# Placing the heads of the row loops at a block boundary of instruction memory, in a two-layer row attention kernel

## The chip, the cores and the metric

The kernel runs on one core of a Trainium2 chip. The metric is the device time of one execution in microseconds. The core's engines are TensorE (PE, with its weight loads shown apart as PEld), VectorE (DVE), ScalarE (ACT), GpSimd (POOL) and SyncE (SP), which here only issues transfers. Each has an instruction stream of its own, and they meet through semaphores.

## The reference

An activation x of 128 rows x 256 tokens x 256 channels goes through two residual attention layers. Everything is float32.

```python
x = x + L0(group_norm(x))      # L0: row attention, 8 heads of 32, layer norm, pair bias, sigmoid gate
x = x + L1(group_norm(x))      # L1: row attention, 4 heads of 64, keys within 16 tokens of the query
# inside a layer, for each of the 128 rows (256 tokens):
#   q, k, v = x @ w;  p = softmax(q k^T + bias);  out = (p v) [* gate] @ w_out
```

The group norm needs statistics of the whole activation, so a layer starts only when the one before it is done with all rows.

## The kernel before

The program has three stages. A first stage (to about 190 us) reads x once for the statistics and builds the pair bias. Then comes layer 0, row by row, and then layer 1, row by row. A projection is three float32r products of split operands; a row's probabilities are transposed by TensorE (L493 in layer 0, L601 in layer 1) into the bank `turn`, from which ScalarE copies the even heads (L692) and VectorE the odd ones (L879) to `probT`.

Nothing schedules this: the order on each engine is written by hand. For each layer and each engine a function `body(m)` issues what that engine does while row m is in the middle of its work (parts of rows m-1, m+1 and m+2 are in it too). The helper `over_rows` calls it: rows up to 3 are written out straight, the next 120 rows run in a hardware loop of 30 passes whose body holds 4 rows (`UNROLL`), and the last 4 rows and what trails them are written out straight again. It is called once a layer on each of the five engines, ten times in all. Each engine loops by itself, with its own counter and its own branch back; there is no barrier at the end of a pass.

So a layer-0 pass is 4 rows on every engine. The built program holds this many instructions in the loop's body (register operations, waits and reads of an accumulator included, each weight load of TensorE counted as one):

| engine | layer 0 body | layer 1 body |
|---|---|---|
| PE | 1391 | 850 |
| DVE | 384 | 194 |
| ACT | 293 | 152 |
| POOL | 128 | 68 |
| SP | 41 | 26 |

Lines that the text speaks of, in layer 0: on VectorE the sum's reciprocal L874 (the first work of a pass), the row minimum over scores and bias L868 (a compute instruction and a read of its accumulator), the copy `turn_copy(7)` L879 (the last work of a pass) and the residual L856 (two instructions a row, so its starts count the rows); on ScalarE the exponential L686, the gate L737 (last of a pass) and the copy L692 (first of a pass); on TensorE the projections L453 and L462 and the transposes L493.

Of the kernel before, what the change touches and what calls it, by code (L numbers as in the profile page):

```python
# [29 lines left out]
ROWS, TOK, CH = 128, 256, 256  # L30
# [22 lines left out]
UNROLL = 4  # L53
# [38 lines left out]
def over_rows(eng, before, after, body):  # L92

    for m in range(-before, UNROLL):
        body(Row(None, m))
    with eng.Fori(0, ROWS // UNROLL - 2) as i:
        for k in range(UNROLL):
            body(Row(i, UNROLL + k))
    for m in range(ROWS - UNROLL, ROWS + after):
        body(Row(None, m))  # L100
# [11 lines left out]
def conv_preact_kernel(nc, xT, x_nat, pairT, w0_d, wf0_d, pair_w, vec0, w1_d, wf1_d, vec1, bv1, ident_d, group_d, band_d, x1T, outT):  # L112
# [5 lines left out]
    with ExitStack() as ctx:  # L118
# [167 lines left out]
        def _(sp):  # L286
# [18 lines left out]
            def rows(n, of, to):  # L305
                def body(m):
                    if (m + -1).exists:

                        wait(sp, y_done[n], m.times(CB))
                        apart(sp, sp_passed)  # L310
                        sp.dma_start(to[:, :, (m + -1).tokens()], y_sb[:, (m.base - 1) % 2]
                                     ).then_inc(y_out[n][(m.base - 1) % 2], 16)
                    if (m + 3).exists and (m.loop is not None or m.base + 3 < ROWS):
                        slot = (m.base + 3) % XSLOTS
                        sp.dma_start(x_sb[:, slot], of[:, :, (m + 3).tokens()]).then_inc(x_in[n][slot], 16)
                        if n == 0:

                            wait(sp, g_done[0], (m + 3).times(1, -1))
                            apart(sp, sp_passed)
                            sp.dma_start(x_tok[:, (m.base + 3) % 2], x_tok_v[:, bass.ds((m + 3).times(TB), TB), :]  # L320
                                         ).then_inc(x_tok_in[(m.base + 3) % 2], 16)

                over_rows(sp, 3, 1, body)
                for s in range(2):
                    sp.wait_ge(y_out[n][s], 16 * ROWS // 2)
# [6 lines left out]
        def _(pool):  # L332
# [13 lines left out]
            def body0(m):  # L346
# [31 lines left out]
                if nxt.exists:  # L378
                    norms(nxt, 0)

            over_rows(pool, 2, 0, body0)

            pool.wait_ge(turn_ps[0][1], PAIRS0 * ROWS)
# [3 lines left out]
            def body1(m):  # L387
                for s in range(HP):
# [11 lines left out]
                    if r.exists:  # L400
                        wait(pool, inv_done[1], r.times(HP, g + 1))
                        apart(pool, pool_passed)
                        for a in range(2):
                            for ib in range(TB):
                                w = prob1[:, r.base % 2, g, a, ib, ib * (TOK - WIN):ib * (TOK - WIN) + WIN]
                                pool.tensor_scalar(w, w, row_inv1[:, r.base % 2, g, a, ib:ib + 1], 1.0,  # L406
                                                   ALU.mult, ALU.mult).then_inc(norm_done[1], 1)

            over_rows(pool, 2, 0, body1)


# [665 lines left out]
```

## Time and profile before

| what | value |
|---|---|
| median of 3 runs | 4012.89 us (4010.4 to 4018.56) |
| profiled execution: time / span | 4010.42 us / 4008.6 us |
| TensorE busy | 3623.4 us, 90% |
| VectorE busy | 3105.6 us, 77% |
| ScalarE busy | 2594.9 us, 65% |
| GpSimd busy | 2002.3 us, 50% |
| mean granted TensorE clock | 0.963 |

Times in the trace are microseconds from the start of the span. In an instruction row the name on the left of the arrow is what is written and the right one what is read; "idle before" is how long the engine sat still, and the name behind it what ended that. "issue" there means that nothing which the profile shows was waited for. [...]

### The profile page before, as it was taken

The page shows a single profiled execution, that of the slowest core. Times are in us where ns is not written, and L with a number is a line of the kernel's source. Part 1 is how long each engine was busy: PE and PEld are TensorE (multiplying, and loading weights), DVE is VectorE, ACT ScalarE, POOL GpSimd, SP SyncE. Part 2 cuts the span into 40 slices and gives each one's busy share as a digit, 9 for nine tenths or more (in the row PEclk, how much of TensorE's full clock was granted, in tenths as well). Part 3 has the DMA queues.
Part 4 walks back from the last instruction along what each step waited for, and adds up shares of the span by engine and source line. Part 5 has one row for each costly group of instructions (what it writes and reads, how often), then busy time and mean ns, then how long its engine had stood idle before and what let it go on. Part 6 is the DMA issues. An engine that isn't in the chain of part 4 may idle for free.

```text
span 4008.6 us, 120698 instructions
## 1 busy us (share of the span) xinstructions
PE 3623.4 (90%) x36234; PEld 3067.0 (77%) x36234; DVE 3105.6 (77%) x11357; ACT 2594.9 (65%) x8615; POOL 2002.3 (50%) x3722
## 2 busy tenths in 40 slices
PE   4479989989899898998989989799999999999999
PEld 1167777777777777777777777688888888888887
DVE  4578888888888888888888888566666666667666
ACT  1067777777777777777777778355555555555554
POOL 0056666666666666666666666233333333333333
PEclk7689999999999999999999999899999999999999
DMA  9901111111111111111111111111111111111111
GB/s 356 355 30 44 48 40 48 48 40 48 40 48 48 40 48 40 48 48 40 48 40 48 46 41 38 32 48 47 47 47 42 47 47 47 47 45 44 47 47 43
DMA packets 189176, 239.59 MB, mean 60 GB/s; under 512 B 11824, under 2 KB 176176, under 8 KB 184752
## 3 DMA queue, kind: packets, MB, share of 16 engines
q1 hardware_dynamic: 184368, 204.17, 16.1%
q10 hardware_dynamic: 4608, 33.56, 2.2%
q14 instruction: 172, 1.41, 0.1%
q8 instruction: 28, 0.46, 0.0%
HBM read 170.57 MB, written 67.11 MB: 59 GB/s over the span
## 4 chain that ended last, share of the span: by engine, by line
PE 49%; DVE 19%; issue 16%; POOL 5%; ACT 5%; DMA 3%; DVEq 2%; ACTq 0%; SPq 0%; POOLq 0%
PE work L453 21%; PE work L462 7%; PE turn L493 6%; PE turn L601 5%; PE mix L614 4%; ACT prob L686 4%; DMA x_chunk<-xT 3%; PE score L480 3%; POOL prob L354 3%; PE score L584 3%; DVE prob L868 2%; DVE probT L879 2%; DVE att L999 2%; DVE kT L920 2%; DVE gstat L948 1%
## 5 line engine op out<-in xcount | busy, mean ns | idle before, releaser
L354 POOL TENSOR_SCALAR prob<-prob,row_inv 128x256 f32<-128x256 f32 x2048 | 1054.4, 533 | 807.9 <-DVE row_inv L874 799.7
L453 PE MATMUL work<-src,w 128*128 128x256 f32 x7680 | 1075.6, 289 | 39.8 <-DVE y_sb L856 29.4
L686 ACT ACTIVATE prob<-prob,row_min 128x256 f32<-128x256 f32 x2048 | 1023.4, 504 | 124.2 <-DVE row_min L868 124.1
L453 PEld LDWEIGHTS work<-src,w 128*128 128x128 f32 x7680 | 946.4, 189 | 161.7 <-issue 84.3
L868 DVE CUSTOM_DVE_ANT_0 prob<-score,neg_bias 128x256 f32<-128x256 f32 x2048 | 755.7, 420 | 130.0 <-PE score L480 86.3
L493 PE MATMUL turn<-ident,prob 128*128 128x128 f32 x4096 | 640.3, 280 | 135.1 <-DVE probT L879 130.0
L406 POOL TENSOR_SCALAR prob<-prob,row_inv 128x160 f32<-128x160 f32 x1024 | 390.7, 400 | 667.5 <-DVE row_inv L992 667.5
L748 ACT ACTIVATE prob<-prob,row_min 128x160 f32<-128x160 f32 x1024 | 426.6, 418 | 436.6 <-DVE row_min L971 436.6
L493 PEld LDWEIGHTS turn<-ident,prob 128*128 128x128 f32 x4096 | 471.5, 143 | 183.1 <-issue 108.3
L692 ACT COPY probT<-turn 128x512 f32<-128x512 f32 x512 | 299.4, 585 | 357.8 <-PE turn L493 357.8
L462 PE MATMUL work<-w,src 128*128 128x256 f32 x3072 | 456.9, 302 | 0.0
L453 PE MATMUL work<-att,wf 128*128 128x256 f32 x3072 | 431.9, 290 | 18.7 <-DVE att L905 2.2
L462 PEld LDWEIGHTS work<-w,src 128*128 128x128 f32 x3072 | 408.5, 204 | 28.7 <-issue 28.3
L453 PEld LDWEIGHTS work<-att,wf 128*128 128x128 f32 x3072 | 382.0, 190 | 39.2 <-DVE att L999 36.6
L879 DVE COPY probT<-turn 128x512 f32<-128x512 f32 x512 | 350.7, 685 | 54.9 <-PE turn L493 39.9
L686 ACT ACTIVATION_READ_ACCUMULATOR prob<-prob,row_min 128x1 f32 x2048 | 393.0, 192 | 0.0
L971 DVE CUSTOM_DVE_ANT_0 prob<-score,band 128x160 f32<-128x160 f32 x1024 | 269.7, 320 | 68.2 <-PE score L584 68.1
L601 PE MATMUL turn<-ident,prob 128*128 128x128 f32 x2048 | 307.7, 273 | 1.5 <-issue 1.5
L1004 DVE COPY probT<-turn 128x320 f32<-128x320 f32 x256 | 124.6, 487 | 214.1 <-PE turn L601 214.1
L480 PE MATMUL score<-kT,nqT 32*128 32x256 f32 x6144 | 251.2, 293 | 42.4 <-DVE kT L920 39.7
L505 PE MATMUL mix<-probT,v_sb 128*32 128x256 f32 x4096 | 274.2, 385 | 0.9 <-DVE probT L879 0.9
L395 POOL TENSOR_SCALAR g_tok<-x_sb,gn_scale,gn_shift 128x256 f32<-128x256 f32 x256 | 140.0, 554 | 266.5 <-DMA x_sb<-x1T 266.0
(86 smaller groups left out, 5242.2 us busy)
## 6 DMA issues: line engine op xcount, KB each, us to landing
pair_chunk<-pairT ACTq DMA_DIRECT2D x32, 1024.0 KB, 7.5
x_chunk<-xT SPq DMA_DIRECT2D x32, 1024.0 KB, 8.2
x_sb<-xT SPq DMA_DIRECT2D x128, 256.0 KB, 3.3
x_tok<-x_nat SPq DMA_DIRECT2D x128, 256.0 KB, 3.3
x1T<-y_sb SPq DMA_DIRECT2D x128, 256.0 KB, 2.2
x_sb<-x1T SPq DMA_DIRECT2D x128, 256.0 KB, 2.9
outT<-y_sb SPq DMA_DIRECT2D x128, 256.0 KB, 2.2
prob<-w_d SPq DMA_DIRECT2D x1, 1024.0 KB, 8.2
```

Source lines behind the costliest of these rows:

```text
L354: pool.tensor_scalar(prob[:, h, ib], prob[:, h, ib], row_inv[:, h, ib:ib + 1], 1.0, ALU.mult, ALU.mult).then_inc(norm_done[0], 1)
L406: pool.tensor_scalar(w, w, row_inv1[:, r.base % 2, g, a, ib:ib + 1], 1.0, ALU.mult, ALU.mult).then_inc(norm_done[1], 1)
L453: ins = pe.matmul(out[:, cb], w[:, of_w, kb, cols + cb * P:cols + (cb + 1) * P], x[:, of_x, kb], start=n == 0, stop=n == len(terms) - 1)
L462: ins = pe.matmul(out[:, tb], x[:, of_x, kb, tb * P:(tb + 1) * P], w[:, of_w, kb, cols:cols + CH], start=n == 0, stop=n == len(terms) - 1)
L480: ins = pe.matmul(score[:, h, ib], nqT[q, r.base % 2, of_q, hg, ib * P:(ib + 1) * P], kT[q, r.base % 2, of_k, hg], start=n == 0, stop=n == ...
L493: ins = pe.transpose(turn[:, jb * TOK + ib * P:jb * TOK + (ib + 1) * P], prob[:, h, ib, jb * P:(jb + 1) * P], ident[:])
L601: ins = pe.transpose(turn[:, n * P:(n + 1) * P], prob1[:, m.base % 2, g, a, ib, jb * P:(jb + 1) * P], ident[:])
L686: act.activation(prob[:, h, ib], prob[:, h, ib], ACT.Exp, bias=row_min[:, h, ib:ib + 1], scale=-1.0, accum_out=row_sum[:, h, ib:ib + 1]).t ...
L692: act.copy(probT[:, h // HPG, h % HPG].rearrange("p b t -> p (b t)"), turn[:]).then_inc(turn_done[0][0], 1)
L748: act.activation(w, w, ACT.Exp, bias=row_min1[:, nxt.base % 2, s, a, ib:ib + 1], scale=-1.0, accum_out=row_sum1[:, nxt.base % 2, s, a, ib: ...
L868: dve.tensor_tensor_reduce(prob[:, h, ib], score[:, h % HPG, ib], neg_bias[:, ib, h], 1.0, 3.0e38, ALU.add, ALU.min, row_min[:, h, ib:ib + ...
L879: dve.tensor_copy(probT[:, h // HPG, h % HPG].rearrange("p b t -> p (b t)"), turn[:]).then_inc(turn_done[0][1], 1)
```

## The change

The loop in `over_rows` is opened with a request that the first instruction of its body be loaded at slot 0 of a block of instruction memory, on the engine that the loop runs on. It holds for all ten row loops; the two chunk loops of the first stage stay as they were. Nothing else is edited.

```diff
 def over_rows(eng, before, after, body):
     for m in range(-before, UNROLL):
         body(Row(None, m))
-    with eng.Fori(0, ROWS // UNROLL - 2) as i:
+    with eng.bass.Fori(0, ROWS // UNROLL - 2, engines=[eng.engine], head_slot={eng.engine: 0}) as i:
         for k in range(UNROLL):
             body(Row(i, UNROLL + k))
     for m in range(ROWS - UNROLL, ROWS + after):
         body(Row(None, m))
```

[...] On VectorE, around the head of the layer-0 loop, the program before reads (the ISA of L96 is the first instruction of a pass, and takes the counter; the ISA rows of L868 are the minimum and the read of its accumulator; waits are not listed):

```order
L845 TENSOR_TENSOR src<-xnT,src 128x512
L879 COPY probT<-turn 128x512
L96 UNCONDITIONAL_BRANCH
L96 ISA
L874 RECIPROCAL row_inv<-row_sum 128x4
L89 ISA x2
L868 ISA prob,row_min<-score,neg_bias 128x256
L868 ISA row_min 128x1
L868 ISA prob,row_min<-score,neg_bias 128x256
L868 ISA row_min 128x1
L868 ISA prob,row_min<-score,neg_bias 128x256
```

With the two waits that stand in that stretch (one ahead of the first L868, one ahead of the third), ten instructions come between the start of a pass and the third minimum. In the changed program the only difference is the added row ahead of the loop:

```order
 L845 TENSOR_TENSOR src<-xnT,src 128x512
 L879 COPY probT<-turn 128x512
+L96 ISA
 L96 UNCONDITIONAL_BRANCH
 L96 ISA
```

The same row is added ahead of both row loops on each of the five engines, and the bodies are unchanged, here on ScalarE at layer 0:

```order
 L686 ACTIVATE prob,row_sum<-prob,row_min 128x256 x2
 L737 ACTIVATE gate<-work,half_gate_b 128x256 x2
+L96 ISA
 L96 UNCONDITIONAL_BRANCH
 L96 ISA
```

## Rows read from the trace of the kernel before

**Rows 1.** Busy time in each stage: layer 0 start, its loop, the passage, layer 1's loop.
```profile
core 0: us, PE busy (x) PEld busy (x) DVE busy (x) ACT busy (x) POOL busy (x), PEclk, DMA share, GB/s
204.00:367.00 163.00, 138.06 (x1460) 116.38 (x1461) 134.70 (x496) 116.77 (x371) 99.29 (x161) 0.93 0.12 36
367.80:2447.00 2079.20, 1888.58 (x20420) 1599.78 (x20419) 1798.95 (x6613) 1611.74 (x5104) 1328.93 (x2205) 0.98 0.15 44
2643.00:3962.00 1319.00, 1305.57 (x12070) 1147.58 (x12070) 913.67 (x3485) 717.46 (x2673) 480.92 (x1161) 1.00 0.15 46
```

**Rows 2.** Who waited for whom, whole span: total us, times, longest us.
```profile
PE turn L493 <- DVE probT L879: 130.0, 140, 3.8
...
DVE row_inv L874 <- issue: 77.5, 29, 3.1
...
DVE prob L868 <- issue: 41.1, 58, 1.4
```

**Rows 3.** Instructions of L856: 29 passes' ends, then four rows without one.
```profile
L856 DVE SCALAR_TENSOR_TENSOR y_sb<-work,vec_sb,x_sb x232: 473/478/481, 386.0 to 2444.4; 128x256 f32<-128x256 f32 x116
L856 DVE SCALAR_TENSOR_TENSOR y_sb<-work,vec_sb,x_sb x8: 477/479/481, 1031.1 to 1081.9; 128x256 f32<-128x256 f32 x8
```

**Rows 4.** Timeline of DVE over one end of a pass: start, duration.
```profile
1013.51 0.68 DVE L879 COPY probT<-turn 128x512 f32<-128x512 f32 x1
1016.61 0.18 DVE L874 RECIPROCAL row_inv<-row_sum 128x4 f32<-128x4 f32 x1 [2.42 <-issue]
1017.00 0.42 DVE L868 CUSTOM_DVE_ANT_0 prob<-score,neg_bias 128x256 f32<-128x256 f32 x1 [0.21 <-issue]
1017.35 0.08 DVE L868 DVE_READ_ACCUMULATOR2_ANT row_min<- 128x1 f32 x1
1017.35 0.42 DVE L868 CUSTOM_DVE_ANT_0 prob<-score,neg_bias 128x256 f32<-128x256 f32 x1
1017.70 0.09 DVE L868 DVE_READ_ACCUMULATOR2_ANT row_min<- 128x1 f32 x1
1018.90 0.42 DVE L868 CUSTOM_DVE_ANT_0 prob<-score,neg_bias 128x256 f32<-128x256 f32 x1 [1.12 <-issue]
```

**Rows 5.** Timeline of PE over the same end of a pass.
```profile
1017.71 1.66 PE L453 MATMUL work<-src,w 128*128 128x256 f32 x12
1022.40 0.89 PE L493 MATMUL turn<-ident,prob 128*128 128x128 f32 x4 [3.03 <-DVE probT L879]
1022.95 2.91 PE L462 MATMUL work<-w,src 128*128 128x256 f32 x12
1025.65 0.79 PE L493 MATMUL turn<-ident,prob 128*128 128x128 f32 x4
```

**Rows 6.** The same PE work one row later.
```profile
1040.30 0.60 PE L493 MATMUL turn<-ident,prob 128*128 128x128 f32 x4
1040.65 1.66 PE L462 MATMUL work<-w,src 128*128 128x256 f32 x12
```

**Rows 7.** Busy time and granted clock: PE's idle stretch, and just after it.
```profile
1019.30:1022.40 3.10, 0.07 (x1) 0.03 (x1) 3.10 (x15) 3.03 (x11) 2.07 (x2) 1.00 0.01 3
1022.60:1026.10 3.50, 3.50 (x19) 3.49 (x18) 2.68 (x9) 2.10 (x7) 2.75 (x5) 0.51 0.00 0
```

**Rows 8.** DMA queues in layer 0's loop, 367 to 2450: packets, MB, share.
```profile
q14 instruction: 146, 1.20, 0.2%
q8 instruction: 1, 0.02, 0.0%
```

**Rows 9.** The instruction queue's packets in 1014 to 1021 us.
```profile
q14 instruction: 3, 0.02, 0.9%
```

**Rows 10.** The same in 1040 to 1042, with all queues.
```profile
DMA packets 1, 0.01 MB, mean 4 GB/s; under 512 B 0, under 2 KB 0, under 8 KB 0
## 3 DMA queue, kind: packets, MB, share of 16 engines
q14 instruction: 1, 0.01, 1.1%
```

**Rows 11.** The instruction queue's packet in 1064 to 1066 us.
```profile
q14 instruction: 1, 0.01, 1.7%
```

**Rows 12.** All DMA queues in layer 1's loop, 2700 to 3900 us.
```profile
q1 hardware_dynamic: 57120, 55.06, 14.8%
issues: line engine op xcount, KB each, median us to landing
```

**Rows 13.** Timeline of ACT over its own end of that pass.
```profile
1013.14 0.20 ACT L686 ACTIVATION_READ_ACCUMULATOR prob<-prob,row_min 128x1 f32 x1
1013.23 0.83 ACT L737 ACTIVATE gate<-work,half_gate_b 128x256 f32<-128x256 f32 x2
1015.01 0.59 ACT L692 COPY probT<-turn 128x512 f32<-128x512 f32 x1 [0.95 <-PE turn L493]
```

## The prediction

> **What bounds the kernel now.** I read the stages first. In layer 1's loop TensorE is busy 1305.57 of 1319 us at full clock: nothing is to be had there. In layer 0's loop it is busy 1888.58 of 2079.2 us at a clock of 0.98, with VectorE at 1798.95 close behind [rows 1]. So layer 0's loop holds some 190 us in which TensorE, the busiest engine, does nothing. Then I read who waits for whom. TensorE's transposes L493 wait 130.0 us for VectorE's copy L879; the longest such wait is 3.8 us. VectorE in its turn has two stretches of idle time that nothing in the profile explains: ahead of the reciprocal L874, 29 times, 77.5 us; and ahead of the minimum L868, 58 times, 41.1 us [rows 2]. A loop of 30 passes has 29 branches back, and L874 is the first work of a pass. So the reader is to look at the branch.
>
> The starts of L856 give the price. Four rows with no branch among them run from 1031.1 to 1081.9, and the last of those eight starts is the second of its row, 0.4 us behind the first: (81.9 - 0.4 - 31.1) / 3 = 16.80 us a row. The 116 rows in the long window run from 386.0 to 2444.4, less the same 0.4: 2058.0 us for 115 steps, 28 of them over a branch [rows 3]. 2058.0 - 115 x 16.80 = 126.0, and 126.0 / 28 = **4.50 us** that each branch back costs, above a row without one.
>
> The timeline of one branch shows how. VectorE ends the pass with a copy at 1013.51 that takes 0.68. The first work of the next pass starts at 1016.61, after 2.42 us idle; two minima follow, and then the third stands still for another 1.12 us [rows 4]. TensorE runs on with what it has, then waits 3.03 us for VectorE's late copy [rows 5]. [...]
>
> **Why VectorE stands still.** The queue marked "instruction" moves 146 packets in the loop's stretch, 29 x 5 + 1, of 1.20 MB, so some 8.2 KB each [rows 8]. In the pass that I followed three of them move around the branch, between 1014 and 1021 us, one at 1040 to 1042 and one at 1064 to 1066 [rows 9 to 11]. Between the latter two VectorE gets through 24 / 71.7 of its 384 instructions (71.7 us is 3 x 16.80 + 21.30), some 128. So a packet is a block of 128 instructions, and as the first stall ends with the first instruction of a pass and the second comes after ten more, the loop's head lies ten instructions ahead of a block's end. The body then covers 10 + 128 + 128 + 118: four blocks. Five are moved in a pass, so one block is fetched ahead of where the engine is, and five don't stay in the engine's memory: at the branch back the first is gone. ScalarE's body of 293 covers three blocks at the least, and with the one ahead four; at its branch it shows only 0.95 us of idle time, ended by TensorE's work [rows 13], and all five packets of a pass are used up by VectorE. So four blocks stay. In layer 1's loop, with 194 instructions on VectorE, the instruction queues don't appear at all [rows 12].
>
> **The change, part by part.**
>
> *The head moves to a block's start, on VectorE in layer 0.* 384 is three blocks exactly; with the one ahead, four. By the count above that stays in memory, the branch finds its target, and nothing is fetched in a pass. Both stalls go, with them TensorE's wait and its slow 3.5 us. 29 x 4.50 = **-130.5 us**. What is late next is what the other three rows of a pass show: their code is the same, so the fourth row should take their 16.80.
>
> *The same on the other engines and in layer 1.* ScalarE (293) keeps to three blocks and one ahead, GpSimd's 128 to one, layer 1's 194 and 152 to two; TensorE's queue moves one packet in the whole loop [rows 8], so its body stays in its larger memory now, and a head at a block's start can only lower the number of blocks. Nothing to gain, nothing to lose: **0**.
>
> *The way into the loop.* [...] The idle times of rows 4 put 2.42 of 3.54 us on the first stall; the second doesn't arise, since a whole block follows the head. So 4.50 x 2.42 / 3.54 = 3.1 us a layer. From below it is 0 (target at hand, or covered). From above it is a full 4.50, and another engine's first stall of 2.42 that falls behind it instead of beside it: 6.9 a layer, 13.8 in all. I take VectorE's alone, since the engines reach their loops within a row of each other and wait together: 2 x 3.1 = **+6.2 us**.
>
> *Sum.* The profiled execution took 4010.42 us: 4010.4 - 130.5 + 6.2 = 3886.1. The median of the three runs shown is 2.5 above it, so **3888 us**, a little over 3% less.
>
> [...]
>
> **The rivals.**
>
> *The branch still misses, but only once.* The fit is exact: the branch back is the last instruction of the third block. If the engine reads a few instructions beyond it, it enters the fourth block, a fifth is fetched ahead and the first is pushed out. Then 2.42 us of idle time stay in each pass and only the second stall goes: 29 x 1.12 = 32 us. 4010.4 - 32 + 6.2 = **3984 us**; if TensorE's shorter idle stretch no longer brings its clock down, 29 x 1.73 = 50 less, 3934. For it: the fit has no slot to spare. Against it: ScalarE shows that four blocks stay, and blocks are moved when the engine has come to a new one, 24 us apart, not early. One in ten.
>
> *The head isn't moved.* If the request is dropped or counts from another origin, the body keeps four blocks and the time stays at 4010 to 4013 us. The request stands right ahead of the loop in the program, but whether the loader heeds it no row shows. 0.04.
>
> *Slower.* The stalls stay in full (the body is a slot longer in memory than in the program, or the read beyond the branch as above, with both waits of a pass as now) and the ten jumps into the loops are paid: 4010.4 + 6.2 = **4017 us**, up to 4024. Its place is the start of each row loop; it decides for slower from 8 us on, that is when another engine's fetch stands behind VectorE's in both layers. Against it speaks all that speaks for the forecast. 0.02.
>
> **How the numbers follow.** What a measurement of this kernel can tell from no change is about 0.2%, 8 us. The forecast has a chance of 0.84, the single miss 0.10, no change 0.04, slower 0.02. The first two are faster, so 0.94, 0.04 and 0.02. Within the forecast the way in gives 3879.9 to 3893.7 for the profiled execution; the runs shown spread up to 8 above it; and if the freed rows differ from their neighbours by 0.2 us each way, that is 6 us more either way. So 3873 to 3908, which leaves out a twentieth of its 0.84. That holds the time 8 times in 10, so the range ends there, before the single miss at 3934 to 3984.
>
> **What would show it.** In the profile after: L856 at 16.8 us in all rows of the loop; no packets of the instruction queue in the loop's passes; the waits "issue" ahead of L874 gone, and those ahead of L868 with it; TensorE's wait L493 for L879 down from 130 to some 130 - 29 x 3.03 = 42 us; the clock of the loop at 1.00 instead of 0.98; layer 1's loop unchanged. One idle stretch of 2 to 3 us on VectorE where each row loop begins. The prediction is wrong if packets still come at each branch (one idle stretch a pass means the single miss, two mean that nothing moved), if the way in costs more than 7 us a layer, or if the freed rows take longer than 17 us because something else is late behind VectorE.

## The result, and the profile after

The changed kernel takes 3892.01 us (median of 4 runs, 3890.4 to 3894.38) against 4012.28 before. The ratio is 0.9698, with a 95% interval of 0.9681 to 0.9715: 3.0% faster. The forecast was 3888, range 3873 to 3908. The profiled execution of the changed kernel took 3892.45 us, 118.0 less than the one of before.

The waits of the whole span, as in [rows 2]:

```profile
DVE prob L868 <- PE score L480: 105.7, 131, 5.9
...
PE turn L493 <- DVE probT L879: 34.8, 126, 2.3
```

Neither VectorE's L874 nor its L868 waits for "issue" any more, and TensorE's wait for the copy L879 fell from 130.0 to 34.8 us. The instructions of L856 in the loop, as in [rows 3], and what the instruction queue moved there, as in [rows 8]:

```profile
L856 DVE SCALAR_TENSOR_TENSOR y_sb<-work,vec_sb,x_sb x234: 472/478/481, 376.3 to 2324.1; 128x256 f32<-128x256 f32 x117
```

```profile
q14 instruction: 1, 0.01, 0.0%
```

(2324.1 - 0.4 - 376.3) / 116 = 16.79 us for every row, branch or not. One packet is left of 146, and it moves before 400 us, near the loop's beginning; none follows up to 2300 us. The stages, with the columns of [rows 1]:

```profile
367.80:2330.00 1962.20, 1854.77 (x20578) 1567.61 (x20577) 1804.61 (x6661) 1612.98 (x5143) 1334.78 (x2223) 1.00 0.16 47
2530.00:3840.00 1310.00, 1296.61 (x11981) 1139.58 (x11980) 907.02 (x3458) 711.85 (x2653) 473.14 (x1150) 1.00 0.15 46
```

The clock of layer 0's loop is 1.00 where it was 0.98, and layer 1's loop is as it was. One end of a pass, the same instructions as in [rows 4]:

```profile
1051.21 0.68 DVE L879 COPY probT<-turn 128x512 f32<-128x512 f32 x1
1051.81 0.16 DVE L874 RECIPROCAL row_inv<-row_sum 128x4 f32<-128x4 f32 x1
1052.07 0.42 DVE L868 CUSTOM_DVE_ANT_0 prob<-score,neg_bias 128x256 f32<-128x256 f32 x1
1052.42 0.08 DVE L868 DVE_READ_ACCUMULATOR2_ANT row_min<- 128x1 f32 x1
1052.42 0.42 DVE L868 CUSTOM_DVE_ANT_0 prob<-score,neg_bias 128x256 f32<-128x256 f32 x1
1052.77 0.09 DVE L868 DVE_READ_ACCUMULATOR2_ANT row_min<- 128x1 f32 x1
1052.77 0.42 DVE L868 CUSTOM_DVE_ANT_0 prob<-score,neg_bias 128x256 f32<-128x256 f32 x1
```

The reciprocal starts 0.60 us after the copy starts, where it took 3.10, and the third minimum follows without a gap. TensorE at that place, as in [rows 5]:

```profile
1055.40 1.67 PE L453 MATMUL work<-src,w 128*128 128x256 f32 x12
1056.91 0.60 PE L493 MATMUL turn<-ident,prob 128*128 128x128 f32 x4
1057.26 1.66 PE L462 MATMUL work<-w,src 128*128 128x256 f32 x12
```

No wait ahead of L493, and L462 takes 1.66 us as in any row.

**The way in is where time was given back.** TensorE's timeline as it enters layer 0's loop, then the granted clock of the stretch behind it:

```profile
304.10 0.60 PE L493 MATMUL turn<-ident,prob 128*128 128x128 f32 x4
309.80 1.65 PE L480 MATMUL score<-kT,nqT 32*128 32x256 f32 x24 [5.11 <-issue]
311.38 1.11 PE L493 MATMUL turn<-ident,prob 128*128 128x128 f32 x4
```

```profile
307.00:314.00 7.00, 4.20 (x44) 2.67 (x44) 1.47 (x8) 1.38 (x4) 3.36 (x4) 0.51 0.02 5
```

TensorE stands still for 5.11 us by itself, waiting for nothing that the profile shows, and then runs at a granted clock of 0.51. The starts of L856 at this place, and where layer 1's loop is entered (the changed kernel, then the one before):

```profile
L856 DVE SCALAR_TENSOR_TENSOR y_sb<-work,vec_sb,x_sb x4: 472/478/481, 301.6 to 325.6; 128x256 f32<-128x256 f32 x4
...
L856 DVE SCALAR_TENSOR_TENSOR y_sb<-work,vec_sb,x_sb x6: 474/476/480, 2460.4 to 2486.1; 128x256 f32<-128x256 f32 x6
```

```profile
L856 DVE SCALAR_TENSOR_TENSOR y_sb<-work,vec_sb,x_sb x6: 474/476/479, 2582.0 to 2604.9; 128x256 f32<-128x256 f32 x6
```

In layer 0 the step is 325.6 - 0.4 - 301.6 = 23.6 us, 6.8 above 16.8. In layer 1 two steps take 2486.1 - 0.4 - 2460.4 = 25.3 where they took 22.5: 2.8 us. (An ordinary row of layer 1 takes 11.37 us; against two of those it is 2.6, the figure that the expectations below use.) Here it is ScalarE that stands still. The waits of the changed kernel have one such stretch:

```profile
ACT kT L755 <- issue: 2.8, 1, 2.8
```

VectorE's next work on `kT` waits 3.94 us for it, and TensorE 2.09 us for a copy of ScalarE's. So the way in costs 9.6 us. The account of the two profiled executions is then 29 x (21.30 - 16.79) = 130.8 gained, 9.6 given back, and the first residual of layer 0 starts 4.9 us later (268.4 for 263.5), behind the first stage. That makes 116.3 of the 118.0. The 4.9 are scatter between executions: in the traces of the kernels below this start lies between 264.2 and 271.0, and four of them that differ in one slot of VectorE's alone have it at 264.2 (slot 0), 265.2 (slot 128), 266.2 (slot 1) and 270.5 (slot 110). The last 1.7 were not followed.

### The profile page after: what moved, and what is told of

Read it like the earlier page. It is cut to its first block, busy times and chain, and to the rows that moved or that the text cites. A ratio compares the mean times of both kernels' runs of the same rounds, so it can differ in the third digit from the quotient of the medians.

```text
span 3890.7 us, 120708 instructions
## 1 busy us (share of the span) xinstructions
PE 3584.2 (92%) x36234; PEld 3026.4 (78%) x36234; DVE 3096.5 (80%) x11357; ACT 2583.4 (66%) x8615; POOL 1993.8 (51%) x3722
## 4 chain that ended last, share of the span: by engine, by line
PE 48%; DVE 18%; issue 13%; POOL 9%; ACT 5%; DMA 4%; DVEq 1%; ACTq 0%; POOLq 0%; SPq 0%
PE work L453 22%; PE work L462 5%; POOL prob L354 5%; PE turn L493 5%; PE turn L601 5%; PE mix L614 5%; ACT prob L686 4%; DMA x_chunk<-xT 3%; PE score L480 3%; PE score L584 3%; DVE att L999 2%; DVE kT L920 2%; POOL g_tok L368 2%; POOL g_tok L365 2%; DVE att L905 2%
## 5 line engine op out<-in xcount | busy, mean ns | idle before, releaser
L868 DVE CUSTOM_DVE_ANT_0 prob<-score,neg_bias 128x256 f32<-128x256 f32 x2048 | 752.9, 420 | 111.9 <-PE score L480 105.7
L493 PE MATMUL turn<-ident,prob 128*128 128x128 f32 x4096 | 627.6, 276 | 37.6 <-DVE probT L879 34.8
L493 PEld LDWEIGHTS turn<-ident,prob 128*128 128x128 f32 x4096 | 463.7, 141 | 80.6 <-POOL prob L354 46.0
L462 PE MATMUL work<-w,src 128*128 128x256 f32 x3072 | 423.1, 287 | 0.0
L462 PEld LDWEIGHTS work<-w,src 128*128 128x128 f32 x3072 | 374.6, 188 | 28.4 <-issue 28.3
L879 DVE COPY probT<-turn 128x512 f32<-128x512 f32 x512 | 350.2, 684 | 26.0 <-PE turn L493 9.8
L601 PE MATMUL turn<-ident,prob 128*128 128x128 f32 x2048 | 307.7, 273 | 3.6 <-ACT probT L760 2.1
L480 PE MATMUL score<-kT,nqT 32*128 32x256 f32 x6144 | 251.9, 294 | 60.1 <-DVE kT L920 53.0
L480 PEld LDWEIGHTS score<-kT,nqT 32*128 32x128 f32 x6144 | 200.4, 184 | 110.9 <-issue 110.8
L395 POOL TENSOR_SCALAR g_tok<-x_sb,gn_scale,gn_shift 128x256 f32<-128x256 f32 x256 | 139.0, 550 | 268.9 <-DMA x_sb<-x1T 268.4
```

The lines of the kernel that those rows point to most:

```text
L462: ins = pe.matmul(out[:, tb], x[:, of_x, kb, tb * P:(tb + 1) * P], w[:, of_w, kb, cols:cols + CH], start=n == 0, stop=n == len(terms) - 1)
L480: ins = pe.matmul(score[:, h, ib], nqT[q, r.base % 2, of_q, hg, ib * P:(ib + 1) * P], kT[q, r.base % 2, of_k, hg], start=n == 0, stop=n == ...
L493: ins = pe.transpose(turn[:, jb * TOK + ib * P:jb * TOK + (ib + 1) * P], prob[:, h, ib, jb * P:(jb + 1) * P], ident[:])
L601: ins = pe.transpose(turn[:, n * P:(n + 1) * P], prob1[:, m.base % 2, g, a, ib, jb * P:(jb + 1) * P], ident[:])
L868: dve.tensor_tensor_reduce(prob[:, h, ib], score[:, h % HPG, ib], neg_bias[:, ib, h], 1.0, 3.0e38, ALU.add, ALU.min, row_min[:, h, ib:ib + ...
L879: dve.tensor_copy(probT[:, h // HPG, h % HPG].rearrange("p b t -> p (b t)"), turn[:]).then_inc(turn_done[0][1], 1)
```

## The experiments

In all of them the loop is opened by a helper that takes a slot for a layer and an engine from a table, and leaves the loop as in the kernel before where the table has none. Results are ratios to the kernel before, run beside them on the same chip. The kernels ran on three occasions; the kernel before had a median of 4011.7, 4011.3 and 4011.4 us there, so times of different occasions can be compared to a few us.

```diff
-    with eng.Fori(0, ROWS // UNROLL - 2) as i:
+    with row_loop(eng, body) as i:
...
+    slot, count = HEADS.get((layer, eng.engine.name)), ROWS // UNROLL - 2
+    if slot is None:
+        return eng.Fori(0, count)
+    return eng.bass.Fori(0, count, engines=[eng.engine], head_slot={eng.engine: slot})
```

### VectorE's layer-0 loop alone

```diff
+HEADS = {(0, 'DVE'): 0}
```

> Only VectorE's layer-0 loop has its head at slot 0 of a block; the nine other row loops are loaded as in the kernel before. Theory (the body must lie in three blocks, so that with the one fetched ahead four are held): the whole gain comes from this loop, 29 x 4.5 = 131 us, and the jumps of the other engines into their loops (TensorE idle 5.1 us and at the low clock after it, in the changed kernel) are not paid, so about 3881 us, some 10 below the changed kernel. Rival (heads of the other engines matter too): the time stays above 3892, towards 4012. No packets of the instruction queue inside the passes by the theory.

Measured: 3879.36 us (3877.33 to 3881.26), ratio 0.9667, 0.9647 to 0.9687. So one loop of the ten has the whole gain, and by the medians 12.6 us more. The changed kernel's way in is 9.6 of that; the other 3 are no more than the two medians scatter by. The instruction queues move nothing from 400 to 2300 us, as expected. At the place where the changed kernel's TensorE stood still, its timeline reads

```profile
304.67 0.60 PE L493 MATMUL turn<-ident,prob 128*128 128x128 f32 x4
305.02 1.66 PE L453 MATMUL work<-src,w 128*128 128x256 f32 x12
```

with no idle time. VectorE's timeline shows none either on the way in, from 298 to 303 us. No version of the study is faster; two below (3880.95 and 3881.9 us) can't be told apart from it.

### The other four engines without VectorE

```diff
+HEADS = {(0, 'PE'): 0, (0, 'Activation'): 0, (0, 'Pool'): 0, (0, 'SP'): 0,
+         (1, 'PE'): 0, (1, 'Activation'): 0, (1, 'Pool'): 0, (1, 'SP'): 0}
```

> The four other engines' row loops at slot 0 in both layers, VectorE's left as in the kernel before. Theory: no gain, only the ways into the loops are paid, 6.7 us in layer 0 and up to 2.6 in layer 1 as measured by rows in the changed kernel: 4012 + 7 to 9 = 4019 to 4021 us. Rival (other engines had part of the gain): below 4012.

Measured: 4019.83 us against 4011.74, ratio 1.0018, 1.0008 to 1.0029. No gain, and the ways in are paid: 8 us, inside the 7 to 9 expected. VectorE's two idle stretches are there as before (77.4 us ahead of L874, 40.3 ahead of L868), and so are the changed kernel's on the way in: TensorE's ahead of L480, here 4.76 us, and ScalarE's ahead of L755, here 2.5.

### One slot too far

```diff
-HEADS = {(0, 'DVE'): 0}
+HEADS = {(0, 'DVE'): 1}
```

> As before, but VectorE's layer-0 head at slot 1: 1 + 384 = 385, so the branch back is alone in a fourth block. Theory (four blocks are held, the next is fetched ahead when the engine enters one): five blocks are needed, the first is gone at each branch back, five packets a pass; only the first of the two idle stretches (2.4 us) appears, since 127 instructions follow the head. 3934 to 3984 us. Rival (it is enough that the head is near a block's start, or that few blocks lie between): about 3881 us. [...]

Measured: 4006.67 us, ratio 0.9985, 0.9974 to 0.9996. A shift of one slot takes away 127 of 132 us. That a body of four blocks misses was right; the size was wrong (3934 to 3984 was expected), it costs nearly what it cost before. The waits and the queue (the loop's stretch, then 1.2 us at one branch) show how:

```profile
PE turn L493 <- DVE probT L879: 123.7, 142, 3.6
DVE row_inv L874 <- issue: 108.0, 29, 4.2
...
DVE prob L868 <- issue: 6.3, 29, 0.2
```

```profile
q14 instruction: 138, 1.13, 0.2%
```

```profile
q14 instruction: 2, 0.02, 6.4%
```

There is one idle stretch a pass, as expected, but of 108.0 / 29 = 3.7 us instead of 2.7 (77.5 / 29 in [rows 2]). Two packets move within 1.2 us at the branch where there was one. The branch is the only instruction in the fourth block. My reading is that entering this block asks for the fifth, and right behind it the branch asks for the first, which has to wait; slot 64 in the next section tests it.

### Two places in the middle of a block

```diff
-HEADS = {(0, 'DVE'): 0}
+HEADS = {(0, 'DVE'): 110}     # and, as a kernel of its own, 64
```

> VectorE's layer-0 head at slot 110, 18 instructions ahead of a block's end, nothing else moved. Theory: four blocks and one ahead as in the kernel before, both idle stretches, the second one shorter by the time of eight more instructions: 3990 to 4012 us. If the gain came from something else that the alignment does (the jump, other slots behind the loop), it stays near 3881.

> VectorE's layer-0 head alone, at slot 64: 64 + 384 = 448, so the body ends 64 instructions into a fourth block. At slot 1 the missing branch cost 3.7 us of idle time, since the fifth block was asked for by the branch's own entry into the fourth block and stood ahead of the block that the branch wanted. Here that fetch is done some 10 us before the branch, and the second block's arrival is covered by 64 instructions. Theory: one idle stretch of 2.4 us a pass, five packets, about what slot 110 gave, 3965 to 3985 us. If the miss costs the same wherever the body ends, it is 4007 as at slot 1.

Measured: slot 110 gives 3980.62 us, ratio 0.9917 (0.9894 to 0.9939), under the 3990 to 4012 that were expected; slot 64 gives 3966.28 us, ratio 0.9885 (0.9869 to 0.9902), inside it. VectorE's waits for "issue", at slot 110 and then at slot 64:

```profile
DVE row_inv L874 <- issue: 76.0, 29, 3.2
...
DVE prob L868 <- issue: 9.0, 40, 0.5
```

```profile
PE turn L493 <- DVE probT L879: 92.8, 140, 2.3
...
DVE row_inv L874 <- issue: 77.9, 29, 2.9
...
DVE prob L868 <- issue: 6.1, 29, 0.2
```

Both have the one stretch of 2.6 to 2.7 us and hardly the second (each has 6 us of it in short waits of 0.2, as slot 1 has): eight more instructions ahead of the block's end were enough to cover most of it, which the expectation for slot 110 had not seen. Slot 64 also has its fifth block early (in a pass near 1070 us one packet moves between 1060 and 1062, and the two at the branch between 1072 and 1077), and the 3.7 us of slot 1 don't come. It ends 87 us above slot 0, so a bare first miss costs 87 / 29 = 3.0 us a pass. Slot 110 lies 14 us above slot 64. Its loop has a clock of 0.98 where slot 64's has 0.99, and 3 us more idle time on VectorE; the 14 us were not followed further.

### ScalarE: three heads

```diff
-HEADS = {(0, 'DVE'): 0}
+HEADS = {(0, 'DVE'): 0, (0, 'Activation'): 100}     # and 91, and 92
```

> VectorE's layer-0 head at slot 0, which alone gave 3879 us, and ScalarE's layer-0 head at slot 100: 100 + 293 = 393, so its body reaches nine instructions into a fourth block. Theory (four blocks are held on ScalarE too, one is always fetched ahead): ScalarE now misses at each branch back as VectorE did, five packets a pass again, an idle stretch of 2.4 to 3.7 us ahead of its copy L692, which TensorE waits for. 29 times something between 2.4 and 4.5 us: 3950 to 4010 us. Rival (only VectorE's fetches are of this kind, or ScalarE's slack covers it): 3879 to 3890 us.

> The same with ScalarE's head nine slots earlier, at slot 91: 91 + 293 = 384, so the branch back is the last instruction of the third block, as VectorE's is at slot 0. Theory: nothing is fetched in the passes, 3879 us and at most one first stall of 3 us on the way in. If the reach into the fourth block is not what decides (a head in the middle of a block is bad by itself), it is as slow as with slot 100.

> VectorE's layer-0 head at slot 0, and ScalarE's at slot 92: 92 + 293 = 385, one instruction more than at slot 91, which was as fast as VectorE alone (3881 us). Theory (ScalarE's branch back now lies alone in a fourth block): five packets a pass, ScalarE idle ahead of L692, slower by 29 times at least the 1.6 us that slot 100 cost, so 3925 us or more. If the edge lies elsewhere, 3881.

Measured: slot 91, where the branch is the last instruction of the third block, gives 3880.95 us (ratio 0.9675, 0.9659 to 0.9691). Slot 92 gives 3934.89 us (0.9803, 0.9786 to 0.9819), and slot 100 gives 3927.85 us (0.9794, 0.9778 to 0.9810). One slot makes 54 us (51 by the ratios, since the two ran on different occasions), on an engine whose body has 293 instructions. The queue in the loop's stretch at slot 91 (both packets move behind 2300 us), and at slot 92 with what ScalarE waited for:

```profile
q14 instruction: 2, 0.02, 0.0%
```

```profile
q14 instruction: 144, 1.18, 0.2%
```

```profile
ACT probT L692 <- issue: 99.0, 29, 3.9
```

ScalarE stands still 99.0 / 29 = 3.4 us a pass at slot 92, but that costs only 54 / 29 = 1.9: the rest lies in idle time that ScalarE has anyway [rows 1, 13]. Its waits for TensorE ahead of the same copy show it, with VectorE's head alone and then at slot 92:

```profile
ACT probT L692 <- PE turn L493: 348.6, 258, 4.0
```

```profile
ACT probT L692 <- PE turn L493: 307.2, 229, 3.8
```

29 such waits, of 41.4 / 29 = 1.4 us each, are gone, and 3.4 - 1.4 = 2.0. The expectation for slot 100 (3950 to 4010 us) missed for this reason: its bound of 2.4 us from below left out ScalarE's own slack. The miss itself is there,

```profile
ACT probT L692 <- issue: 68.1, 21, 3.6
```

3.2 us each (the trace puts the other eight of the 29 down to TensorE's L505, 22.0 us), and costs 47 / 29 = 1.6 us a pass.

### The other half of 256 slots

```diff
-HEADS = {(0, 'DVE'): 0}
+HEADS = {(0, 'DVE'): 128}
```

> VectorE's layer-0 head alone, at slot 128 instead of 0. Theory (blocks of 128): the passes are as with slot 0, without packets; the way in may differ by a first stall of 2.4 us, 3.1 us in time: 3879 to 3883 us. [...]

Measured: 3881.9 us, ratio 0.9676, 0.9660 to 0.9692. It is 2.5 us above slot 0, less than the two can be told apart by, but the waits have the one stretch that was expected, on the way in, and no other:

```profile
DVE row_inv L874 <- issue: 2.4, 1, 2.4
```

By the starts of L856 the two steps there take 334.7 - 0.4 - 298.4 = 35.9 us for 33.6, so VectorE's stall on the way in costs 2.3 us, where 3.1 was reckoned.

So 128 is as good a start of a block as 0 (3881.9 and 3879.36 us), while slot 1, with the same 384 instructions, takes 4006.67. With ScalarE's step between slots 91 and 92 and the five packets a pass of the slow placements, the measurements decide for blocks of 128 and four of them held, on VectorE and ScalarE.

### The way in

```diff
-HEADS = {(0, 'DVE'): 0}
+HEADS = {(0, 'DVE'): 0, (0, 'PE'): 0}
```

> VectorE's and TensorE's layer-0 heads at slot 0, the others as in the kernel before. In the changed kernel TensorE stood still for 5.1 us of its own on entering layer 0's loop, and the row there took 6.7 us more. Theory (that is TensorE's own jump past the block that it had fetched ahead): 3879 + 6.7 = 3886 us. Rival (it was SyncE's or ScalarE's jump that TensorE felt): 3879 us.

Measured: 3887.06 us (3884.94 to 3888.47), ratio 0.9692, 0.9676 to 0.9708; 7.7 us above VectorE alone, which is hardly more than two such medians differ by. The trace says it more plainly: the step at the loop's head takes 23.8 us for 16.8, and TensorE's timeline has the same hole as in the changed kernel:

```profile
302.74 0.60 PE L493 MATMUL turn<-ident,prob 128*128 128x128 f32 x4
308.60 1.66 PE L480 MATMUL score<-kT,nqT 32*128 32x256 f32 x24 [5.26 <-issue]
```

That it is a fetch is likely and not more: between 303.3 and 308.6 us two packets of the instruction queues move here, one of them the 0.02 MB of `q8`, and with VectorE's head alone none moves from 303 to 311. That `q8` is TensorE's shows in its pace: in the kernel before it moves 10 packets between 228 and 354 us, where the rows are written out straight, while TensorE has 2593 records (1297 matmuls and 1296 weight loads), so one for some 260.

The other way round, all heads but TensorE's:

```diff
+HEADS = {(0, 'DVE'): 0, (0, 'Activation'): 0, (0, 'Pool'): 0, (0, 'SP'): 0,
+         (1, 'DVE'): 0, (1, 'Activation'): 0, (1, 'Pool'): 0, (1, 'SP'): 0}
```

> The changed kernel without TensorE's two heads; VectorE, ScalarE, GpSimd and SyncE at slot 0 in both layers. Theory (6.7 us of the way in is TensorE's jump in layer 0, the 2.6 us in layer 1 is not its own): 3892 less 6.7, plus at most 3 for the stalls of the others that TensorE's own had covered, so 3885 to 3888 us. Rival (the others' stalls fill the same place): 3892.

Measured: 3885.61 us (3883.53 to 3889.38), as expected, and 6.4 below the changed kernel (which ran on another occasion; both have a ratio to the kernel before, 0.9686 and 0.9698). The rows are surer than this difference: the step at layer 0's loop takes 18.9 us here (2.1 above a plain row) for the changed kernel's 23.6, and the one at layer 1's loop 13.2 for 13.9 (a plain row there is 11.4). What is left of the way in are two stretches on ScalarE, one a layer:

```profile
ACT probT L692 <- issue: 3.7, 1, 3.7
...
ACT kT L755 <- issue: 2.1, 1, 2.1
```

## Why the prediction was right, point by point

- *VectorE stands still at the branch back, 29 times, for 4.50 us each.* Right. 29 x 4.51 us came free, and VectorE's layer-0 loop alone brought it (3879 us). TensorE's wait for the copy is 34.8 us where some 42 was forecast.
- *The block is 128 instructions, four stay, the next one is fetched ahead.* Right. Slots 0 and 128 are fast (3879 and 3882 us), slot 1 is not (4007); ScalarE's edge lies between slots 91 and 92 (3881 and 3935 us), exactly where 293 instructions leave the third block. The fast placements move no packet from 400 to 2300 us, the one before 29 x 5 + 1 in the loop [rows 8].
- *The clock's part.* The low stretches of [rows 7] went with the idle stretches: the loop's clock is 1.00. In the low stretch behind one branch TensorE's work is longer by (2.91 - 1.66) + (0.89 - 0.60) + (0.79 - 0.60) = 1.73 us [rows 5, 6], the term in the rival's 3934; with 3.03 us idle that makes 4.76, beside the 4.50 measured by rows. What the low clock and the idle time cost apart from each other was not measured.
- *"What is late next is what the other three rows of a pass show."* Right: 16.79 us against 16.80.
- *The other engines: 0.* Right for the passes (the other four alone gave nothing: 4019.83 us against 4011.74).
- *The way in, 2 x 3.1 = 6.2 us, VectorE's alone.* Mis-sized, and its place was wrong. No run shows the 3.1 us a layer: the way in measured 9.6 us, 6.8 in layer 0 and 2.8 in layer 1. VectorE shows none of the idle stretches of 2 to 3 us that I had forecast where each row loop begins; with its head at slot 128 it has one, and that costs 2.3 us. In layer 0 it is TensorE that stands still, and I had counted nothing for it, since TensorE's body stays loaded in the passes [rows 8] and I looked at the passes alone. It costs 6.8 us there: 5.11 idle and a stretch at a clock of 0.51. That this stays under my bound of 6.9 a layer is luck, since no term of the bound is TensorE's. In layer 1 it is 2.8 and ScalarE's: that engine stands still once, with TensorE's heads (2.8 us) and without them (2.1). Why these two stand still on the way in, and VectorE at slot 0 does not, was not followed; that a block had not been fetched ahead is my reading. The profiled execution took 3892.45 us where the sum gave 3886.1. Of these 6.3 us the way in makes 3.4 and the later start of layer 0 4.9, with 0.3 from the passes and the 1.7 that were not followed the other way. That the median came within 4 us of 3888 is in part chance.
- *The rival with a single miss, 3984 or 3934.* Its mechanism (a read beyond the branch pushes the first block out) doesn't occur: with the branch as the very last instruction of the third block no packet moves in the passes, 400 to 2300 us, on two engines. Its price was about right for a bare first miss (3966 and 3981 us), and too low for a body that ends just inside the fourth block (4007).

## What to carry to other kernels

Here an idle stretch that ended with "issue" on the first work of a loop's pass, as often as the loop branches back (29 times, 77.5 us), came with five packets of the instruction queue a pass, and both went when the loop's head was placed. So look for such packets beside such a stretch, and count the blocks from them. A body that touches three blocks of 128 slots and no fourth stays loaded, on VectorE (384 instructions from slot 0) and on ScalarE (293 from slot 91): no packet moves in its passes. One slot more costs 127 us on VectorE, almost as much as the placement before, and 54 on ScalarE. Align only the loop that needs it: a placed head can cost an idle stretch on the way in, and TensorE's was the dearest (6.8 us in layer 0, where VectorE's at slot 128 cost 2.3 and at slot 0 none was seen).

## What the runs showed that I had not expected

- On the way into layer 0's loop TensorE, with its head placed, stood still for 4.8 to 5.3 us in three kernels (5.11, 4.76, 5.26), where VectorE's one miss on the way in (slot 128) was 2.4.
- A fetch ahead seems to stand in the way of a wanted one. With the branch as the first instruction of a new block the idle stretch is 3.7 us, with 64 instructions between 2.7 us, for the same five packets a pass.
- What an idle stretch costs depends on the engine's slack: 3.4 us a pass costs 1.9 us on ScalarE, and a miss of 2.7 us costs 3.0 on VectorE, whose late copy TensorE waits for. TensorE's wait for it is (92.8 - 34.4) / 29 = 2.0 us a pass longer at slot 64 than at slot 0.
